# Gated experts in slots of 256 rows: transposed first products from copied weights, y stored by slot and gathered per token

**Trace summary.** The page is one execution under the profiler, slowest core; times in us unless marked ns, Lnnn a source line. Parts: engine busy times, 40 slices in busy tenths (PEclk is TensorE's granted clock), DMA queues, the critical chain, the costliest instruction groups (busy, mean ns, idle before and its releaser), DMA issues. The chain is left out here.

```text
span 1152.3 us, 20557 instructions
## 1 busy us (share of the span) xinstructions
PE 908.1 (79%) x6472; PEld 706.4 (61%) x6474; DVE 751.9 (65%) x1754; ACT 607.0 (53%) x1424; POOL 295.6 (26%) x277
## 2 busy tenths in 40 slices
PE   3499999956365379999970579898989677999998
PEld 3377877844254267888750356566666446777775
DVE  3456667696756934444436658686869746889987
ACT  0044344344414244444434557676767566888885
POOL 1497300043100557777754010102000000000000
PEclk8799999978586579999995679999999788999999
DMA  9704200000001011111123384544530015465440
GB/s 384 296 7 133 83 0 1 1 0 1 1 1 73 1 35 54 50 51 52 51 53 131 87 200 108 120 120 116 130 73 2 1 24 128 101 113 107 91 82 19
DMA packets 37410, 88.70 MB, mean 77 GB/s; under 512 B 6082, under 2 KB 7634, under 8 KB 35944
## 3 DMA queue, kind: packets, MB, share of 16 engines
q1 hardware_dynamic: 32744, 78.52, 25.1%
q0 software_dynamic: 4608, 9.45, 2.9%
HBM read 70.51 MB, written 17.43 MB: 76 GB/s over the span
## 5 line engine op out<-in xcount | busy, mean ns | idle before, releaser
L2189 ACT ACTIVATE f_prob<-psum,f_neg_max 128x128 f32<-128x128 f32 (+7 forms) x128 | 95.4, 746 | 41.8 <-DVE f_neg_max L2124 40.6
L2124 DVE TENSOR_REDUCE f_neg_max<-psum 128x1 f32<-128x128 f32 (+7 forms) x128 | 95.9, 751 | 27.4 <-PE psum L2033 26.3
L1742 ACT ACTIVATE e_hid<-psum,f_b 128x512 f32<-128x512 f32 x128 | 87.7, 690 | 32.3 <-PE psum L90 30.5
L1814 DVE TENSOR_TENSOR e_weighted_lo<-e_weighted,e_weighted_hi 128x512 fp32r<-128x512 f32 x128 | 88.5, 691 | 24.3 <-ACT e_weighted_hi L1748 18.4
L1015 PE MATMUL psum<-ident,y 128*128 128x128 f32 x128 | 34.1, 419 | 83.3 <-ACT y L975 82.7
L2047 PE MATMUL psum<-ident,f_prob 128*128 128x128 f32 x576 | 87.9, 280 | 11.5 <-DVE f_probT L2130 6.0
L1810 DVE TENSOR_TENSOR e_weighted<-e_hid,e_gate_all 128x512 f32<-128x512 f32 x128 | 87.6, 685 | 11.1 <-DMA e_gate_all<-gate_rows 11.1
L1542 DVE TENSOR_TENSOR e_hid<-e_gate,psum 128x342 f32<-128x342 f32 x72 | 36.8, 511 | 81.3 <-ACT e_gate L1496 77.1
L1748 ACT CAST e_weighted_hi<-e_weighted 128x512 fp32r<-128x512 f32 x128 | 78.3, 612 | 8.7 <-DVE e_weighted L1810 8.7
L1015 PEld LDWEIGHTS psum<-ident,y 128*128 128x128 f32 x128 | 22.5, 211 | 94.7 <-ACT y L975 93.8
L1403 POOL DMA_INDIRECT y_rows<-e_y_out,e_scatter_to x72 | 71.0, 987 | 30.0 <-issue 19.8
(11 more groups left out here) (413 smaller groups left out, 2393.2 us busy)
## 6 DMA issues: line engine op xcount, KB each, us to landing
e_gate_all<-gate_rows SPq DMA_DIRECT2D x16, 1024.0 KB, 11.6
conv_xs<-in_x_rows SPq DMA_DIRECT2D x8, 1152.0 KB, 20.1
qk_parts<-y SPq DMA_DIRECT2D x32, 256.0 KB, 3.7
f_q<-qk_parts SPq DMA_DIRECT2D x32, 256.0 KB, 5.3
f_k<-qk_parts SPq DMA_DIRECT2D x20, 256.0 KB, 7.6
conv_taps<-in_taps SPq DMA_DIRECT2D x8, 512.0 KB, 20.6
y<-qk_parts SPq DMA_DIRECT2D x12, 256.0 KB, 4.9
b_stage<-in_w SPq DMA_DIRECT2D x4, 684.0 KB, 4.2
```

What stands on the lines that cost most here:

```text
L1742: s.activation(hid[n % HID][:], ps[:, n % 4], ACT.Gelu, bias=k.f1_b[:, n:n + 1]).then_inc(hid_taken, 1)
L1814: v.tensor_tensor(w_lo[n % RING], weighted[n % RING][:], w_hi[n % RING].bitcast(F32), ALU.subtract).then_inc(lo_ready, 1)
L2124: v.tensor_reduce(neg_max[:, n:n + 1], sc(n), AX.X, ALU.max, negate=True).then_inc(max_ready, 1)
L2189: s.activation(prob[n % 4][:, 0:(n // HEADS + 1) * P], sc(n), ACT.Exp, bias=neg_max[:, n:n + 1], accum_out=total[:, n:n + 1]).then_inc(pro ...
```

**Starting point.**

| what | value |
|---|---|
| median time | 1151.14 us |
| the profiled execution: its time, its span | 1154.03 us, 1152.3 us |
| busy over the span: PE, DVE, ACT, POOL | 79%, 65%, 53%, 26% |
| first gather of x issued | 408.22 us |
| last scatter of y issued, and its length | 599.67 us, 0.97 us |
| PE busy and granted clock, 500 to 520 us | 19.25 of 20 us, 1.00 |
| PE busy and granted clock, 640 to 660 us | 11.38 of 20 us, 0.64 |
| PE busy and granted clock, 380 to 400 us | 6.71 of 20 us, 0.50 |

**Task.**

```python
logits = flat @ router_w.T                        # 8 experts
topk_probs, topk_idx = top_k(softmax(logits), 2)
gates = topk_probs / (sum(topk_probs) + 1e-9)     # of the two experts of each token
h1, h3 = flat @ w1[e], flat @ w3[e]               # 128 -> 342
y = (silu(h1) * h3) @ w2[e]                       # 342 -> 128
out = sum over the two experts of gates * y
```

**Modification.** Slots have 256 rows, and there are 39. The first products take the weights as the stationary operand and x as the moving one, in three chunks of 128, 128 and 86 hidden units, so the hidden rows come out transposed and the turn of them falls away. A stationary operand is read from a fixed place: SyncE copies the slot's four pieces of w1 and w3 (128 x 4 x 342 elements) inside SBUF to one of two buffers, `w_now`. SyncE also stores y slot by slot, in order; after the last store GpSimd gathers y per tile of 128 tokens, twice 32 times, and VectorE weights and adds it. The lists shrink: no scatter rows, and GpSimd's multiplications in making them go to ScalarE and VectorE.

```diff
-MOST = B * N // P
+SLOT = 2 * P
+MOST = B * N // SLOT
-SLOTS = -(-(GROUPS + E - 1) // TURN) * TURN
+SLOTS = PAIRS // SLOT + E - 1
+HALVES = 2 * SLOTS
...
                     for n in range(GROUPS // BATCH):
...
+                        for j in range(BY_ACT):
+                            nc.scalar.activation(numbered[n % 2][:, j, 0], block_hot[n % 2][:, j], ACT.Copy,
+                                                 scale=float((n * BATCH + j) % TILES)).then_inc(by_tile, 1)
...
+                for i in range(SLOTS):
+                    if i >= 4:
+                        pool.wait_ge(x_turned, i - 3)
+                    for half in range(2):
+                        at = 2 * i + half
+                        g.indirect_dma_start(x_in[i % 4][:, half], None, x_rows,
+                                             bass.IndirectOffsetOnAxis(gather_from[:, at:at + 1], 0)).then_inc(gathered[i % 4], 16)
+                for i in range(4):
+                    pool.wait_ge(stored[i], 16 * len(range(i, SLOTS, 4)))
+                for tile in range(TILES):
+                    for q in range(2):
+                        at = q * TILES + tile
+                        g.indirect_dma_start(y_in[q][:, tile], None, y_rows,
+                                             bass.IndirectOffsetOnAxis(pair_row[:, at:at + 1], 0)).then_inc(y_got[tile // EACH], 16)
...
+                def upper(i, j, c):
+                    chunk = i * NC2 + c
+                    if not (in_first(i, 2) and chunk < H_BANKS):
+                        pe.wait_ge(multiplied, chunk - H_BANKS + 1)
+                    lo, n = cs[c]
+                    bank = H_T[(j * NC2 + c) % H_BANKS]
+                    w = w_now[j % 2]
+                    for which in range(2):
+                        mm = product(t, bank[0:n, which], (w[:, 2 * which, lo:lo + n], w[:, 2 * which + 1, lo:lo + n]),
+                                     (x_hi[j % 2][:], x_lo[j % 2][:]))
+                    mm.then_inc(h_ready, 1)
...
+                def slot(i, j):
+                    if not (isinstance(i, int) and i + 1 == SLOTS):
+                        load_expert(i + 1, j + 1)
+                        turn_x(i + 1, j + 1)
                     pe.wait_ge(lo_taken, i + 1)
...
+                    pe.wait_ge(w_loaded[j % 2], (i - j % 2) * 8 + 16)
+                    upper(i, j, 0)
+                    if not in_first(i, 1):
+                        lower(i - 1, (j - 1) % 4, expert(j - 1))
+                    upper(i, j, 1)
+                    upper(i, j, 2)
...
+                def slot(i, j):
+                    if not (isinstance(i, int) and i + 1 == SLOTS):
+                        take_x(i + 1, j + 1)
+                    multiply(i, j, 0)
+                    multiply(i, j, 1)
+                    if not in_first(i, 1):
+                        take_y(i - 1, (j - 1) % 4)
+                    multiply(i, j, 2)
...
+                def copy_weights(i):
+                    if i >= 2:
+                        sp.wait_ge(h_ready, NC2 * (i - 1))
+                    e = sp.value_load(expert_of[0:1, i:i + 1], min_val=0, max_val=E - 1)
+                    sp.dma_start(w_now[i % 2][:].bitcast(F32), k.w13[:].rearrange("p f (e h) -> p f e h", e=E)[:, :, bass.ds(e, 1)]
+                                 .rearrange("p f e h -> p f (e h)").bitcast(F32)).then_inc(w_loaded[i % 2], 16)
+
+                copy_weights(0)
+                copy_weights(1)
+                for i in range(SLOTS):
+                    if i + 1 < SLOTS and i:
+                        copy_weights(i + 1)
+                    sp.wait_ge(y_taken, i + 1)
+                    sp.dma_start(y_rows[i * SLOT:i * SLOT + SLOT].rearrange("(h p) c -> p h c", p=P),
+                                 y_out[i % 4][:]).then_inc(stored[i % 4], 16)
```

More of the change, by code:

```diff
@@ L9 @@
+from collections import namedtuple
 from contextlib import ExitStack
@@ L82, in __init__ @@
         self.hi, self.lo = (k.sb(name + part, shape, F32R, ctx=ctx) for part in ("_hi", "_lo"))
+Parts = namedtuple("Parts", "hi lo")
 def product(t, out, left, right, first=True, last=True):
@@ L109, in place_weights @@
     a = k.a
-    k.w1 = Split(k, "w1", [P, E * H2], swiglu_ctx)
-    k.w3 = Split(k, "w3", [P, E * H2], swiglu_ctx)
+    k.w13 = k.sb("w13", [P, 4, E * H2], F32R, ctx=swiglu_ctx)
+    k.w1, k.w3 = Parts(k.w13[:, 0], k.w13[:, 1]), Parts(k.w13[:, 2], k.w13[:, 3])
     k.router2 = Split(k, "router2", [P, P], swiglu_ctx)
@@ L1178, in swiglu_experts @@
     x_rows = nc.dram_tensor("x_rows", (B * N, C), F32, kind="Internal").ap()
-    y_rows = nc.dram_tensor("y_rows", (PAIRS + SLOTS * P, C), F32, kind="Internal").ap()
+    y_rows = nc.dram_tensor("y_rows", (SLOTS * SLOT, C), F32, kind="Internal").ap()
     with ExitStack() as ctx:
@@ L1190, in swiglu_experts @@
             before8 = sbo("before8", [P, E, E])
[L1191 to L1194 removed]
+            steps, numbers = sbo("steps", [P, MOST]), sbo("numbers", [P, P], BF16)
+            first_row, part_no = sbo("first_row", [P, HALVES], BF16), sbo("part_no", [P, 1])
             mask, counts = sbo("mask", [P, GROUPS, E], BF16), sbo("counts", [GROUPS, E], BF16)
@@ L1207, in swiglu_experts @@
             lane_hot = [sbo(f"lane_hot{i}", [P, BATCH, P], BF16) for i in range(2)]
-            block_hot = [sbo(f"block_hot{i}", [P, BATCH, SLOTS], BF16) for i in range(2)]
-            numbered = [sbo(f"numbered{i}", [P, BATCH, 2, SLOTS], BF16) for i in range(2)]
-            pair, second, empty = sbo("pair", [P, SLOTS]), sbo("second", [P, SLOTS]), sbo("empty", [P, SLOTS])
+            block_hot = [sbo(f"block_hot{i}", [P, BATCH, HALVES], BF16) for i in range(2)]
+            numbered = [sbo(f"numbered{i}", [P, BATCH, 2, HALVES], BF16) for i in range(2)]
+            by_tile_row = sbo("by_tile_row", [P, HALVES])
+            BY_ACT = 6
             consts, masked, counted, counts_taken = sem("consts"), sem("masked"), sem("counted"), sem("counts_taken")
             spread, ranked, totalled, step = sem("spread"), sem("ranked"), sem("totalled"), sem("step")
-            hot, by_group, by_part, hot_used = sem("hot"), sem("by_group"), sem("by_part"), sem("hot_used")
-            RANK, COUNT, TOTAL, LIST = ps[:, 0], ps[0:GROUPS, 1, 0:E], ps[:, 2, 0:E], ps[:, 3, 0:2 * SLOTS]
+            hot, by_tile, by_part, hot_used = sem("hot"), sem("by_tile"), sem("by_part"), sem("hot_used")
+            tile_of = sem("tile_of")
+            RANK, COUNT, TOTAL, LIST = ps[:, 0], ps[0:GROUPS, 1, 0:E], ps[:, 2, 0:E], ps[:, 3, 0:2 * HALVES]
             STEPS = 12
@@ L1241, in _ @@
                                     channel_multiplier=0).then_inc(consts, 1)
[L1242 to L1248, removed]
                 @block.tensor
@@ L1253, in _ @@
                     r.tensor(pe)
-                    pe.wait_ge(consts, 11)
+                    pe.wait_ge(consts, 9)
                     pe.wait_ge(masked, 2)
@@ L1270, in _ @@
                             pe.wait_ge(hot, 2 * n + 2)
-                            pe.wait_ge(by_group, n + 1)
+                            pe.wait_ge(by_tile, n * BY_ACT + BY_ACT)
+                            pe.wait_ge(tile_of, (n + 1) * (BATCH - BY_ACT))
                             pe.wait_ge(by_part, n + 1)
@@ L1278, in _ @@
                     r.scalar(act)
-                    act.wait_ge(consts, 11)
+                    act.wait_ge(consts, 9)
                     for n in range(GROUPS // BATCH):
@@ L1299, in _ @@
                     r.vector(dve)
-                    dve.wait_ge(consts, 11)
+                    dve.wait_ge(consts, 9)
                     ids8 = k.expert_ids[:].unsqueeze(1).to_broadcast([P, TILES, E])
@@ L1326, in _ @@
                     done(v.tensor_reduce(slot[:], rank[:], AX.X, ALU.add))
-                    done(v.tensor_copy(slot_int[:], slot[:]))
-                    done(v.tensor_scalar(lane_int[:], slot_int[:], P - 1, None, ALU.bitwise_and))
+                    done(v.tensor_copy(pair_row[:], slot[:]))
+                    done(v.tensor_scalar(lane_int[:], pair_row[:], P - 1, None, ALU.bitwise_and))
                     done(v.tensor_copy(lane[:], lane_int[:]))
@@ L1335, in _ @@
                             dve.wait_ge(hot_used, (n - 1) * BATCH)
-                        v.tensor_tensor(block_hot[n % 2][:], first_slot[:].unsqueeze(1).to_broadcast([P, BATCH, SLOTS]),
-                                        block_of[:, some].unsqueeze(2).to_broadcast([P, BATCH, SLOTS]),
+                        v.tensor_tensor(block_hot[n % 2][:], first_row[:].unsqueeze(1).to_broadcast([P, BATCH, HALVES]),
+                                        block_of[:, some].unsqueeze(2).to_broadcast([P, BATCH, HALVES]),
                                         ALU.is_equal).then_inc(hot, 1)
@@ L1341, in _ @@
                                         ALU.is_equal).then_inc(hot, 1)
-                    done(v.tensor_tensor(passed[:], first_slot[0:1].unsqueeze(2).to_broadcast([1, SLOTS, E]),
+                        dve.wait_ge(hot, 2 * n + 1)
```

(252 more changed lines are left out.)

14 lines of the change are left out of this document (6 added, 8 removed).

**After the run.** Slower: a run takes 26.6% more time than it did.

The kernel takes 1457.2 us (median of four runs, 1456.76 to 1458.6) against 1151.12 us: the ratio is 1.2656, with a 95% interval of 1.2634 to 1.2678. It is slower by 306 us, 27%. The profiled execution's span is 1455.2 us against 1152.3.

What follows compares the result with a forecast made beforehand. The prediction took GpSimd to bound the slots before, and a ring of weight copy, TensorE and y after, at 11.3 us a slot. Its sum was 1151 + 249 + 66 - 5 = 1461 us, range 1370 to 1545.

Steps and rivals of the forecast that it cites:

- making the lists, until the first gather: Before the slots, where the lists are made: the forecast had the change give back about 5 us.
- the slots, until the last y: The 39 slots at 11.3 us each: forecast 441 us against 192 before, 249 us more.
- the end of the stage: After the slots: 64 gathers of 1.27 us alone, 81 us, with 5 around them, against 20 us: 66 more.
- GpSimd would stop bounding the slots: In the slots: GpSimd, the bound before at 2.57 us a slot, has its work there halved by the change.
- TensorE's pace: TensorE's work per 256-row slot: products and two turns give 3.9 us; 39 slots at that pace would take 155 us.
- a ring of about 11.3 us: In each slot: copy waits for y, y for TensorE, nothing hides the copy; 10 us, taken as 11.3 with the clock.
- The copy was put at 4.7 us: Weight copy in each slot: 700 KB, near the 684 KB that land in 4.2 us, 4.7 for shorter rows.
- The store and the register: Step of each slot between taking y and the next weight copy: forecast about 0.8 us.
- TensorE's three pieces: In each slot: chunk 0 (0.7 us), second product (1.5) and chunk 1 (0.7), together 2.9 us, growing towards 5.8.
- Silu, multiplication and taking y: Steps of each slot after chunk 1: forecast 1.6 us together, each about 0.4 from 0.51 at 342 columns.
- TensorE would wait over half the time and its clock fall: In the slots: TensorE waits over half the time, so its clock falls and its 2.9 us grow towards 5.8.
- The strongest way named for the kernel not to be slower: Hidden copies, slots at 3.9 us, last gathers under 0.9 us each: 1148 us; chances: faster 0.02, same 0.01.

**Why the prediction was right, and which terms were off.**

The main cause: SyncE asked for a slot's weights only after y of an earlier slot had been taken, at the end of the slot before, so that copy and TensorE worked one after the other; a slot of 256 rows took 11.21 us. With the copies alone asked for one slot earlier, ahead of that wait, the kernel took 1220.81 us instead of 1457.2: the order was worth 236 of the 306 us. The second cause: 64 gathers of y, one every 1.25 us, run after the last store with nothing beside them. With plain loads in their place, which leave out the choice of rows, the kernel took 1389.12 us, 68 less. Together the two are 304 of the 306 us.

The forecast was 1461 us, 1370 to 1545; the time is 1457.2 us. Term by term, by the two traces, whose spans differ by 302.9 us:

| term | forecast, us | measured, us |
|---|---|---|
| making the lists, until the first gather (408.22 to 400.51) | -5 | -7.7 |
| the slots, until the last y (192.4 to 443.0) | +249 | +250.5 |
| the end of the stage (21.0 to 86.3) | +66 | +65.4 |
| from the end of the stage to the end (530.7 to 525.4) | 0 | -5.3 |

- That GpSimd would stop bounding the slots: right. It was busy 141 of 193 us there and is busy 74 of 443.
- That TensorE's pace would be 3.9 us a slot: right, 0.12 us short. With copies for two slots only, so that no later slot waits for weights, the slots ran at 4.02 us, TensorE busy 58 of 60 us.
- That the copy, y and TensorE form a ring of about 11.3 us: right. The measured mean is 11.21 us, and taking y ahead of the multiplication of chunk 1, with copies and products untouched, brought it to 9.32 us and the kernel to 1383.04 us.
- The sizes inside the ring: three were missed and cancelled, so that 249 us against 250.5 is partly luck. The copy was put at 4.7 us, more than the 4.2 us of a load of the same size, because its rows are shorter; that step failed: the median from issue to landing is 3.8 us, and from the issue to the next slot's first product 4.0 us pass on average. The store and the register were put at 0.8 us and take 1.1. TensorE's three pieces were put at 2.9 us, and 1.3 us was added for the clock: 4.2 us; over 37 slots of the trace they average 4.8 us, from 3.1 to 5.3. Silu, multiplication and taking y were put at 1.6 us and take 1.5.
- That TensorE would wait over half the time and its clock fall: the first just missed, as it was busy 234 of 443 us, the second right in kind. Before a slot TensorE waits 5.4 us on average (35 waits between 440 and 840 us). In 38 of the 39 slots the first products start 0.21 us apart, the 1.2 GHz level (granted clock 0.50 from 615.75 to 617.20 us), and in some slots they come 0.12 us apart in the second half, the 2.4 GHz level (1.00 from 608.38 to 609.85 us); the granted clock over the slots is 0.73 against 0.97 before. Section "HAM oscillation — how this bites in real kernels" of the Trainium skill's page "TensorE: Matmul & The Clock Gate" describes a loop of products in which every round starts at the low clock after the DMA wait ahead of it. The trace agrees in that, though a slot's products take longer here than the wait: 6.7 us from 615.75 us on, and 5.2 us of waiting behind them. At the full clock the three pieces take 2.87 us (median of the kernel whose copies are asked for earlier), so the clock costs 1.9 us of a slot on average and 2.4 at most. No run held the clock up with the ring in place, so its share of the 250 us is bounded by this, not measured.
- That the lists would give back 5 us, for which no row was named: too small, it was 7.7. Each of the eight passes that make them took 2.75 us and takes 2.03, which is 5.1 us over the seven steps between them; VectorE's comparison of slot numbers in a pass took 1.70 us while GpSimd multiplied and takes 0.80 now that GpSimd does nothing there. The other 2.6 us were not taken apart.
- That 64 gathers and 5 us around them would make the end 66 us longer: right, 65.4. The gathers take 79.9 us instead of 81, and 6.4 us lie around them.
- The last 5 us were not in the forecast: the next layer norm begins 2.3 us after VectorE's last addition instead of 5.6, and the rest is 2 us shorter. In both traces the layer norm waits for GpSimd to drain, until 627.05 us before, where GpSimd's own last addition runs to 623.8 us, and until 931.87 us after. With plain loads at the end, where GpSimd has nothing to do, it begins 0.3 us after the last addition. The other 2 us stay open.

The strongest way named for the kernel not to be slower needed hidden copies and gathers under 0.9 us each. With copies for the first two slots only the kernel took 1185.59 us, still 33 us above the kernel before, because the gathers at the end take 1.25 us each whatever the slots do.

**What to carry to other kernels.**

When a copy into one of two buffers and a store share an engine's program, look at which wait stands ahead of the copy in that program: a wait for a result of the current round puts the next round's load in series with the computation, whatever the buffers would allow. Draw the ring in which each round's load depends on the last round's result, and add its pieces. And GpSimd's time for indirect DMAs was not saved here by moving them: 72 scatters of about 1.3 us that ran beside the products became 64 gathers of 1.25 us that run beside nothing.

**What the runs showed of the hardware.**

- Copies of 684 KB inside SBUF, in rows of 1368 bytes (342 values of 4), landed in 3.8 us (3.6 to 4.7), no slower than 684 KB loaded from HBM (4.2 us), and in 3.9 us when, asked for earlier, they ran beside products, gathers and stores. The Trainium skill's page "DMA: Bandwidth & Descriptors", section "Anatomy of one DMA — SWDGE (gpsimd) path", fits a DMA's time as 2.0 us and the bytes over 436 KB per us; that is given for DMAs of GpSimd, and an estimate by it for these 700,416 bytes is 3.6 us, so the trace agrees although SyncE issued them.
- A comparison on VectorE over 128 x 576 elements took 1.70 us beside a GpSimd multiplication, 0.76 us ahead of it, and 0.80 us over 128 x 624 elements in the changed kernel.
- Products with 256 moving columns start every 0.12 us at the full clock and every 0.21 us at half; the 190 ns that a weight load is shown with at the full clock did not delay them.
